# Four neighbouring tokens per partition, the second batch's preparation later, and a reordered start in an attention and expert kernel

## The chip, the cores and the metric

The kernel runs on the eight cores of one Trainium2 chip, one expert and two batches on each core, with no exchange between them. The time is device time in microseconds of the slowest core; a profiled execution is read core by core. Engines are named as in the profile: PE is TensorE's matmuls, PEld its weight loads, DVE is VectorE, ACT ScalarE, POOL GpSimd, SP the engine that issues the DMAs.

## The reference, cut to what matters

For each batch, x is 512 tokens of 256 numbers; adj is a 512 by 512 matrix of booleans.

```
n = layernorm(x)
q, k, v = n @ Wq, n @ Wk, n @ Wv              # four heads of 64
sim = q @ k.T / 8;  sim = where(adj, sim, -max)
x = x + softmax(sim) @ v @ Wo + bo
xf = layernorm(x)
a = (layernorm(xf) * g + b) @ attn_w.T + attn_b + xf
h = gelu(a @ fc1.T + fc1_b)                   # 1024 wide, the core's expert
x = x + gelu((h @ fc2.T + fc2_b) @ next_w.T + next_b)
```

Attention doesn't depend on the order in which the tokens stand, as long as x's rows, both sides of adj and the output's rows use one and the same order.

## The kernel before

A core works on its two batches in 128-row tiles. Tokens are spread over the 128 partitions, `QT` = 4 token tiles per batch; token t*128+p lies on partition p in tile t. All products are made from a high and a low part in fp32r: ScalarE copies a value into its high part, VectorE (or GpSimd) subtracts that from the original and writes the low part, TensorE multiplies high by high, high by low and low by high.

The order of every engine is written out by hand. Each engine first runs a list of steps (`PE_START`, `ACT_START`, `DVE_START`, `POOL_START`) and then a loop over 55 slots; `..._STEPS` says which steps stand at which place of a slot. The loop itself carries one attention tile per slot, for 32 tiles (2 batches x 4 heads x 4 token tiles): in slot s TensorE makes score product s+3 (two matmuls, L626 and L627, `scores`) and transposes the probabilities of tile s-3 (L637, `prob_transposes`); VectorE inverts the sum of tile s-1, masks and takes the maximum of tile s+2 (L1007, `mask_and_max`), and makes the low part of the transposed tile s-4; ScalarE makes the exponentials of tile s and the high part of tile s-4; GpSimd divides tile s-1 (L1169) in most slots. The two score banks alternate, so score product g waits until mask g-2 is done. A step that is placed at (s, place) stands between these, in its engine's order, and an engine never runs ahead of a step that waits.

The steps that matter here:

- SP loads, in this order: x of batch 0 in two halves, the first part of w_qkv (q and k of heads 0 and 1), adj of batch 0, x of batch 1 in two halves, parts 2 and 3 of w_qkv, and the rest. The load of w_fc1 into the buffer that w_qkv used waits for all three low parts of w_qkv (L499).
- `x_stats` (L935, the statistics of two token tiles, `stats1`) and `normalise_x` (L949, `normx`, writes `normed`) on VectorE, with GpSimd's `x_roots` (`roots1`) between them; then TensorE transposes two token tiles (`xT`, L546), ScalarE makes the high part (`x_hi`, L768, step `x`) and VectorE the low part (step `x`).
- `wqkv_high` (L763, ScalarE) and `wqkv_low` (L921, VectorE) split one part of w_qkv.
- The first q and k products (`first_qk_products`) are made in two halves of columns, each behind the low part of its half of xT.
- `make_masks` (L1156, GpSimd) turns adj's bytes into bf16 masks, 4 tiles a batch; `add_b_o` (L1148, step `xbo`) adds b_o to x's rows.
- `fc1` on GpSimd splits a quarter of w_fc1, high part and low part (L1126).

The elementwise instructions are recorded at the line of their helper: L761 is any high part on ScalarE, L919 any low part on VectorE, L946 a normalisation, L929 and L932 statistics.

## Time and profile before

| what | us |
|---|---|
| median of 3 runs (lowest, highest) | 168.92 (168.75, 169.38) |
| profiled execution: span of the slowest core | 167.8 |
| what the median has above that span | 1.1 |
| spans of the eight cores | 164.2 to 167.8 |
| busy on the slowest core: PE, DVE, ACT, POOL | 157.8, 115.7, 108.2, 71.2 |

For the profiled execution the profile gives the spans of the cores, from the first to the last instruction, and no device time beside them; so the third line of the table sets the median of the runs against the span. A busy PE is not PE at its peak, as matmuls are pipelined. The granted clock is a share of TensorE's full 2.4 GHz: 0.50 is its lower level, 1.2 GHz. In the timeline a row with x2 or x4 is that many instructions merged.

### The profile page before, as it was taken

The numbers are of one execution on the slowest core, as the hardware profiler recorded it, in microseconds if no ns is written. First come the engines' busy times: TensorE is split into PE (matmuls) and PEld (weight loads), VectorE is DVE, ScalarE is ACT, GpSimd is POOL, SyncE is SP. The second block draws the span as 40 slices with busy tenths as digits, with TensorE's granted clock in tenths as the row PEclk, the third lists the DMA queues.
The fourth block names the chain that finished last, engine by engine and source line by source line (L and its number), as shares of the span: only waits on it lengthen the run. The fifth ranks groups of instructions, "written<-read, shape, count | busy, mean of one in ns | idle before, by whom it ended". The sixth has DMA issues, their size and how long they took to land.

```text
span 167.8 us, 2362 instructions; the slowest of 8 cores (164.2 to 167.8 us)
## 1 busy us (share of the span) xinstructions
PE 157.8 (94%) x752; PEld 116.2 (69%) x752; DVE 115.7 (69%) x271; ACT 108.2 (64%) x213; POOL 71.2 (42%) x85
## 2 busy tenths in 40 slices
PE   7768799999999999999998899999999999999992
PEld 2257365777666766678766678888978788888872
DVE  1678997588789798999999994544885742532123
ACT  3215767699798999999684979837035527961131
POOL 1474988276785598657172456005360000000000
PEclk9978955899999999999999999999999999999999
DMA  4897170000000016000000000000000010000003
GB/s 116 232 282 153 12 240 4 0 0 4 0 0 0 0 45 210 0 0 4 0 0 0 0 0 0 6 0 0 2 0 4 0 62 32 4 0 31 0 0 125
DMA packets 6510, 6.58 MB, mean 39 GB/s; under 512 B 481, under 2 KB 6242, under 8 KB 6498
## 3 DMA queue, kind: packets, MB, share of 16 engines
q1 hardware_dynamic: 6498, 6.43, 13.7%
q8 instruction: 6, 0.10, 0.2%
q14 instruction: 6, 0.05, 0.1%
HBM read 5.38 MB, written 1.05 MB: 38 GB/s over the span
## 4 chain that ended last, share of the span: by engine, by line
PE 72%; ACT 8%; DVE 6%; DMA 5%; POOL 4%; issue 3%; SPq 2%; DVEq 0%; POOLq 0%
PE work_ps L518 28%; PE pT_ps L637 7%; PE score_ps L693 7%; PE pT_ps L693 7%; PE score_ps L627 6%; DMA w_raw<-in_w_qkv 5%; PE score_ps L626 4%; PE work_ps L710 3%; PE o_ps L652 3%; PE o_ps L651 3%; ACT qk L761 2%; ACT pT_hi L761 2%; ACT probs L794 2%; PE work_ps L722 1%; POOL x_rows L1153 1%
## 5 line engine op out<-in xcount | busy, mean ns | idle before, releaser
L1169 POOL TENSOR_TENSOR probs<-probs,inv_total 128x512 f32<-128x512 f32 x26 | 27.1, 1046 | 18.3 <-DVE inv_total L1014 18.3
L919 DVE TENSOR_TENSOR pT_lo<-pT_ps,pT_hi 128x512 fp32r<-128x512 f32 x32 | 21.9, 684 | 4.6 <-ACT pT_hi L761 4.5
L1007 DVE CUSTOM_DVE_ANT_0 probs<-score_ps,mask 128x512 f32<-128x512 f32 x32 | 21.7, 681 | 3.2 <-PE score_ps L627 2.8
L794 ACT ACTIVATE probs<-probs,shift 128x512 f32<-128x512 f32 x32 | 22.9, 715 | 0.9 <-DVE shift L1007 0.8
L637 PE MATMUL pT_ps<-ident,probs 128*128 128x128 f32 x128 | 20.6, 284 | 1.7 <-DVE pT_lo L919 1.7
L761 ACT ACTIVATE pT_hi<-pT_ps 128x512 fp32r<-128x512 f32 x32 | 18.9, 592 | 4.9 <-PE pT_ps L637 4.6
L919 DVE TENSOR_TENSOR wqkv_split<-hid,qk 128x512 fp32r<-128x512 f32 x16 | 12.2, 765 | 14.3 <-ACT qk L761 14.3
L637 PEld LDWEIGHTS pT_ps<-ident,probs 128*128 128x128 f32 x128 | 13.7, 140 | 8.9 <-issue 6.8
L627 PE MATMUL score_ps<-wqkv_split,qk 64*128 64x512 f32 x32 | 16.8, 524 | 0.0
L761 ACT ACTIVATE qk<-work_ps 64x512 fp32r<-64x512 f32 x24 | 14.2, 592 | 3.9 <-PE work_ps L518 3.4
L853 ACT ACTIVATE hid<-work_ps,cols 128x512 f32<-128x512 f32 x16 | 10.9, 683 | 8.2 <-PE work_ps L518 7.9
L626 PE MATMUL score_ps<-qk 128*128 128x512 f32 x32 | 15.3, 479 | 0.9 <-DVE shift L1007 0.5
L518 PE MATMUL work_ps<-xT_hi,wqkv_split 128*128 128x512 f32 (+1 forms) x40 | 13.9, 414 | 0.8 <-DVE xT_lo L919 0.8
L651 PE MATMUL o_ps<-pT_hi,v_cat 128*128 128x512 f32 x32 | 13.2, 413 | 0.0
L518 PE MATMUL work_ps<-aT_hi,fc_hi 128*128 128x512 f32 x32 | 12.8, 401 | 0.0
L627 PEld LDWEIGHTS score_ps<-wqkv_split,qk 64*128 64x128 f32 x32 | 6.2, 192 | 9.6 <-issue 9.6
L518 PE MATMUL work_ps<-aT_hi,fc_lo 128*128 128x512 f32 x32 | 12.7, 396 | 0.0
L652 PE MATMUL o_ps<-pT_lo,v_cat 128*128 128x512 f32 x32 | 12.7, 396 | 0.0
L518 PE MATMUL work_ps<-aT_lo,fc_hi 128*128 128x512 f32 x32 | 12.6, 395 | 0.0
L1126 POOL TENSOR_TENSOR oT_lo<-o_f,oT_hi 128x512 fp32r<-128x512 f32 x4 | 5.5, 1386 | 16.7 <-ACT oT_hi L761 16.7
L1126 POOL TENSOR_TENSOR fc_lo<-w_raw,fc_hi 128x512 fp32r<-128x512 f32 x8 | 10.6, 1328 | 0.6
L518 PEld LDWEIGHTS work_ps<-xT_hi,wqkv_split 128*128 128x128 f32 x40 | 8.6, 229 | 2.9 <-DVE xT_lo L919 1.3
(118 smaller groups left out, 365.0 us busy)
## 6 DMA issues: line engine op xcount, KB each, us to landing
w_raw<-in_w_fc SPq DMA_DIRECT2D x2, 1024.0 KB, 5.6
x_rows<-in_x SPq DMA_DIRECT2D x4, 256.0 KB, 5.8
w_raw<-in_w_qkv SPq DMA_DIRECT2D x3, 256.0 KB, 7.4
hid<-in_w_sq SPq DMA_DIRECT2D x1, 768.0 KB, 8.1
adj_words<-in_adj SPq DMA_DIRECT2D x2, 256.0 KB, 6.3
out<-mask SPq DMA_DIRECT2D x4, 128.0 KB, 1.7
out<-n_rows SPq DMA_DIRECT2D x4, 128.0 KB, 1.8
bo_rows<-in_b_o SPq DMA_DIRECT2D x1, 128.0 KB, 7.5
```

The lines of the kernel that those rows point to most:

```text
L518: last = mm(ps, lhs[a](c), rhs[b](c), start=(i == 0), stop=(i == len(passes) - 1))
L626: mm(score_ps[g % 2][:], q_stack[:, h, tile], k_stack[:, h, :], start=True, stop=False)
L627: mm(score_ps[g % 2][:], q_stack[own, h, tile], k_lo[own, h // 2, :], start=False, stop=True).then_inc(scores_ready, 1)
L637: last = nc.tensor.transpose(ps[:, c * P:(c + 1) * P], probs[:, g % RING, c * P:(c + 1) * P], ident[:])
L651: mm(o_ps[:], v_cat[:, c, h, :], pT_hi[:, head % 2, c, :], start=(c == 0), stop=False)
L652: last = mm(o_ps[:], v_cat[:, c, h, :], pT_lo[:, head % 2, c, :], start=False, stop=(c == QT - 1))
L693: last = mm(fc2_ps[b][c_out][:], w[:, j, c_out * P:(c_out + 1) * P], h[:, j, :], start=(j == 0 and i == 0), stop=(j == HC - 1 and i == 2))
L761: A(dst, src, ACT.Copy).then_inc(done, 1)
L794: A(probs[:, i, :], probs[:, i, :], ACT.Exp, bias=shift[:, i:i + 1], scale=-1.0, accum_out=total[:, i:i + 1]).then_inc(exp_done, 1)
L919: V.tensor_tensor(dst, src, f32(hi), ALU.subtract).then_inc(done, 1)
L1007: V.tensor_tensor_reduce(out=probs[:, i, :], in0=score_ps[g % 2][:], in1=mask[:, b, t, :], scale=-SCALE, scalar=3.0e38, op0=ALU.add, op1=A ...
L1169: G.tensor_tensor(probs[:, i, :], probs[:, i, :], inv_total[:, i:i + 1].broadcast_to([P, TOKENS]), ALU.mult).then_inc(probs_done["pool"], 1)
```

## The change

- Partition p holds tokens 4p to 4p+3 of a batch instead of tokens p, 128+p, 256+p and 384+p. That holds for the loads of x and adj and for the stores. Adj's columns stay in their order in SBUF, so `make_masks` reads them with a stride of four bytes and writes the mask with its columns in the kernel's token order.
- SP issues x of batch 1 behind parts 2 and 3 of w_qkv instead of ahead of them.
- ScalarE makes the high part of xT's second half before the second part of w_qkv, and the third part of w_qkv after the k and q of head 1.
- VectorE normalises both halves of batch 0 before w_qkv's first low part. The third low part of w_qkv goes to slot 1, the statistics of batch 1 to slots 1 and 2, its normalisations to slots 5 and 6.
- GpSimd makes the roots of batch 1 in slots 2 and 3, its masks in slot 8, its addition of b_o in slot 12; the first fc1 step goes from slot 2 to slot 3, and batch 0's addition of b_o stays in slot 0.

```diff
@@ -85,9 +85,9 @@
     (35, 0): [('nextb', 1, 0), ('nextb', 1, 1), ('nextb', 1, 2), ('next', 1, 3)],
     (47, 2): [('nextb', 1, 3)],
 }
-ACT_START = [('wqkv', 0, 0), ('x', 0, 0), ('wqkv', 0, 1), ('x', 0, 1), ('k', 0, 0), ('q', 0, 0)]
+ACT_START = [('wqkv', 0, 0), ('x', 0, 0), ('x', 0, 1), ('wqkv', 0, 1), ('k', 0, 0), ('q', 0, 0)]
 ACT_STEPS = {
-    (0, 0): [('wqkv', 0, 2), ('k', 0, 1), ('q', 0, 1)],
+    (0, 0): [('k', 0, 1), ('q', 0, 1), ('wqkv', 0, 2)],
     (0, 3): [('q', 0, 2)],
     (1, 0): [('q', 0, 3)],
     (2, 2): [('k', 0, 2)],
@@ -146,13 +146,17 @@
     (54, 0): [('z', 1, 3)],
 }
 DVE_START = [
-    ('stats1', 0, 0), ('stats1', 0, 1), ('normx', 0, 0), ('wqkv', 0, 0), ('normx', 0, 1), ('x', 0, 0),
-    ('stats1', 1, 0), ('x', 0, 1), ('stats1', 1, 1), ('wqkv', 0, 1), ('normx', 1, 0), ('k', 0, 0),
-    ('q', 0, 0), ('wqkv', 0, 2),
+    ('stats1', 0, 0), ('stats1', 0, 1), ('normx', 0, 0), ('normx', 0, 1), ('wqkv', 0, 0), ('x', 0, 0),
+    ('x', 0, 1), ('wqkv', 0, 1), ('k', 0, 0), ('q', 0, 0),
 ]
 DVE_STEPS = {
-    (0, 0): [('q', 0, 1), ('normx', 1, 1)],
+    (0, 0): [('q', 0, 1)],
     (0, 3): [('k', 0, 1)],
+    (1, 0): [('wqkv', 0, 2)],
+    (1, 2): [('stats1', 1, 0)],
+    (2, 1): [('stats1', 1, 1)],
+    (5, 2): [('normx', 1, 0)],
+    (6, 2): [('normx', 1, 1)],
     (1, 3): [('q', 0, 2)],
     (3, 0): [('k', 0, 2)],
     (3, 2): [('q', 0, 3)],
@@ -215,9 +219,12 @@
 }
 POOL_START = [('roots1', 0, 0), ('roots1', 0, 1)]
 POOL_STEPS = {
-    (0, 0): [('masks', 0, 0), ('roots1', 1, 0), ('roots1', 1, 1), ('xbo', 0, 0)],
-    (0, 1): [('masks', 1, 0), ('xbo', 1, 0)],
-    (2, 0): [('fc1', 0, 0)],
+    (0, 0): [('masks', 0, 0)],
+    (0, 1): [('xbo', 0, 0)],
+    (2, 0): [('roots1', 1, 0)],
+    (3, 0): [('roots1', 1, 1), ('fc1', 0, 0)],
+    (8, 1): [('masks', 1, 0)],
+    (12, 1): [('xbo', 1, 0)],
     (6, 1): [('fc1', 0, 1)],
     (10, 1): [('fc1', 0, 2)],
     (11, 1): [('wsq', 0, 0)],
@@ -471,9 +478,9 @@
 
         @block.sync
         def _(sp):
-            x_d = x.rearrange("b (t p) d -> b p t d", p=P)
-            adj_d = adj.rearrange("b (t p) k -> b p t k", p=P)
-            out_d = out.rearrange("b (t p) d -> b p t d", p=P)
+            x_d = x.rearrange("b (p t) d -> b p t d", t=QT)
+            adj_d = adj.rearrange("b (p t) k -> b p t k", t=QT)
+            out_d = out.rearrange("b (p t) d -> b p t d", t=QT)
             wqkv_d = w_qkv.rearrange("(c p) n -> p c n", p=P)
             def load_x(b):
                 for i in range(2):
@@ -487,9 +494,9 @@
             load_x(0)
             load_wqkv(0)
             sp.dma_start(adj_words[:, 0], adj_d[0]).then_inc(adj_in[0], 16)
-            load_x(1)
             load_wqkv(1)
             load_wqkv(2)
+            load_x(1)
             sp.dma_start(cols[:], columns).then_inc(cols_in, 16)
             sp.dma_start(w_raw_sq, w_sq.rearrange("w (c p) n -> p w c n", p=P)).then_inc(wsq_in, 16)
             sp.dma_start(bo_rows[:], b_o.partition_broadcast(P)).then_inc(bo_in, 16)
@@ -1160,7 +1167,8 @@
                     pool.wait_ge(scores_ready, 1)
                 wait_alone(pool, adj_in[b], 16, pool_passed)
                 for t in range(QT):
-                    G.tensor_scalar(mask[:, b, t, :], adj_u8[:, b, t, :], -1.0, -MASKED, ALU.add,
+                    G.tensor_scalar(mask[:, b, t, :].rearrange("q (t p) -> q t p", t=QT),
+                                    adj_u8[:, b, t, :].rearrange("q (p t) -> q t p", t=QT), -1.0, -MASKED, ALU.add,
                                     ALU.mult).then_inc(mask_done, 1)
 
             def divide(g):
```

## Rows read from the trace of the kernel before

**Rows 1.** List of cores: span, mean granted TensorE clock
```profile
core 0: 167.8 us, clock 0.959
...
core 7: 164.2 us, clock 0.987
```

**Rows 2.** Busy by stretch, core 0: PE, PEld, DVE, ACT, POOL, clock, DMA share, GB/s
```profile
20.00:31.00 11.00, 11.00 (x27) 6.79 (x27) 9.19 (x23) 6.91 (x15) 8.62 (x9) 0.54 0.36 98
```

**Rows 3.** Busy by stretch, core 7, same columns
```profile
20.00:31.00 11.00, 10.56 (x51) 7.01 (x51) 10.59 (x30) 10.37 (x23) 9.29 (x10) 1.00 0.32 98
```

**Rows 4.** Timeline of TensorE, core 0: start us, us, what [idle before <- releaser]
```profile
13.97 0.39 PE L518 MATMUL work_ps<-xT_hi,wqkv_split 128*128 128x256 f32 x1 [0.54 <-DVE xT_lo L919]
...
17.69 0.49 PE L626 MATMUL score_ps<-qk 128*128 128x512 f32 x1 [0.39 <-DVE qk L919]
...
40.05 0.48 PE L626 MATMUL score_ps<-qk 128*128 128x512 f32 x1
```

**Rows 5.** Timeline of TensorE, core 7
```profile
14.17 0.39 PE L518 MATMUL work_ps<-xT_hi,wqkv_split 128*128 128x256 f32 x1 [1.26 <-DVE xT_lo L919]
...
17.88 0.49 PE L626 MATMUL score_ps<-qk 128*128 128x512 f32 x1 [0.37 <-DVE qk L919]
...
18.74 0.50 PE L626 MATMUL score_ps<-qk 128*128 128x512 f32 x1
...
20.20 0.50 PE L626 MATMUL score_ps<-qk 128*128 128x512 f32 x1 [0.53 <-DVE shift L1007]
...
27.08 0.39 PE L626 MATMUL score_ps<-qk 128*128 128x512 f32 x1
...
34.26 0.48 PE L626 MATMUL score_ps<-qk 128*128 128x512 f32 x1
...
36.40 0.48 PE L626 MATMUL score_ps<-qk 128*128 128x512 f32 x1
```

**Rows 6.** Timeline of ScalarE, core 7
```profile
12.28 0.63 ACT L761 ACTIVATE wqkv_split<-w_raw 128x512 fp32r<-128x512 f32 x1 [3.89 <-DMA w_raw<-in_w_qkv]
```

**Rows 7.** Timeline of VectorE, core 7
```profile
14.03 0.74 DVE L929 BATCH_NORM_STATS2 stats<-x_rows 128x6 f32<-128x256 f32 x2
...
15.09 0.66 DVE L919 TENSOR_TENSOR wqkv_split<-w_raw,wqkv_split 128x512 fp32r<-128x512 f32 x1
...
15.66 0.73 DVE L946 TENSOR_SCALAR normed<-x_rows,moments,rstd 128x256 f32<-128x256 f32 x2
...
17.86 1.68 DVE L919 TENSOR_TENSOR wqkv_split<-w_raw,wqkv_split 128x512 fp32r<-128x512 f32 x1
...
19.46 0.68 DVE L1007 CUSTOM_DVE_ANT_0 probs<-score_ps,mask 128x512 f32<-128x512 f32 x1
...
25.98 0.68 DVE L1007 CUSTOM_DVE_ANT_0 probs<-score_ps,mask 128x512 f32<-128x512 f32 x1
...
33.36 0.08 DVE L1007 DVE_READ_ACCUMULATOR2_ANT shift<- 128x1 f32 x1
```

**Rows 8.** Timeline of GpSimd, core 7
```profile
10.38 2.36 POOL L1163 TENSOR_SCALAR mask<-adj_words 128x512 bf16<-128x512 uint8 x4 [2.78 <-DMA adj_words<-in_adj]
...
16.61 2.37 POOL L1153 TENSOR_TENSOR x_rows<-x_rows,bo_rows 128x1024 f32<-128x1024 f32 x1
```

**Rows 9.** Timelines of VectorE and GpSimd, core 0, from 87 us
```profile
88.27 1.44 DVE L946 TENSOR_SCALAR normed<-x_rows,moments,rstd 128x256 f32<-128x256 f32 x2
...
88.44 1.13 POOL L1169 TENSOR_TENSOR probs<-probs,inv_total 128x512 f32<-128x512 f32 x1 [0.92 <-DVE inv_total L1014]
```

**Rows 10.** Timelines of GpSimd and TensorE, core 0, 40 to 50 us
```profile
41.97 1.04 POOL L1169 TENSOR_TENSOR probs<-probs,inv_total 128x512 f32<-128x512 f32 x1 [1.50 <-DVE inv_total L1014]
...
49.23 0.66 PE L637 MATMUL pT_ps<-ident,probs 128*128 128x128 f32 x4
```

**Rows 11.** The page of core 0: costliest groups, and DMA issues (us to landing)
```profile
L1126 POOL TENSOR_TENSOR fc_lo<-w_raw,fc_hi 128x512 fp32r<-128x512 f32 x8 | 10.6, 1328 | 0.6
...
w_raw<-in_w_fc SPq DMA_DIRECT2D x2, 1024.0 KB, 5.6
```

## The prediction

> **What bounds the kernel now.** Read the list of cores first [rows 1]: core 0 ends at 167.8 us with the lowest granted clock, core 7 at 164.2. Then the busy times by stretch: from 20 to 31 us TensorE was granted 0.54 on core 0, mostly its lower level of 1.2 GHz, and was busy all the time [rows 2]; on core 7 it had 1.00, 2.4 GHz, and there VectorE was busy 10.59 of 11 us and TensorE 10.56 [rows 3]. Then TensorE's instructions in order of time. I number the score products 0 to 31. On core 0 product 0 starts at 17.69 and product 11 at 40.05 [rows 4]; on core 7 at 17.88 and 36.40 [rows 5]. After product 11 both cores need the same: 167.8 - 40.05 = 127.75 and 164.2 - 36.40 = 127.8. So the cores differ only before product 11, and what the change does is read from when it starts there. Two things set that: when product 0 starts, and who is late between 0 and 11. At full clock those eleven steps take 18.5 us and both TensorE and VectorE are full; on core 0 they take 22.4, and TensorE alone is the bound.
>
> The sum is made against the profiled execution, whose span of 167.8 us is its slowest core. The median of the runs shown, 168.92, lies 1.1 above; I carry that 1.1.
>
> **Part 1, the earlier second half of xT: a gain.** On core 7 TensorE has idled 1.26 us when the product with xT's second half begins at 14.17 [rows 5]. ScalarE had waited 3.89 us for the second part of w_qkv, until 12.28 [rows 6], and the high part of xT's second half is queued behind that, though its transposes had long been done. In the new order the high part comes at once and the products of both halves run back to back. VectorE's low parts also start about 0.3 us earlier, since w_qkv's low part goes behind both normalisations. Core 7: 1.26 + 0.3, and some 0.1 more from ScalarE's now being free: 1.7 us. On core 0 the pause is 0.54 [rows 4], and the start 0.5 us earlier falls where its clock is still full: 1.1 us. The load of that part now stands two transfers (512 KB) earlier, so it should land near 10 to 11 us, ahead of its use.
>
> **Part 2, a lighter queue before the first mask: a gain.** On core 7 the first mask on VectorE starts at 19.46 behind the low part of w_qkv's third part, which took 1.68 us from 17.86 where the same form took 0.66 at 15.09 [rows 7]; GpSimd was then on its 2.37 us addition of b_o [rows 8]. That step moves to slot 1. The first mask then follows product 0 directly, 0.87 behind it, and product 2 no longer waits: it started at 20.20, where two products of 0.86 each (17.88 to 18.74) would give 19.60 [rows 5]. Gain 0.6 us more up to product 2. The addition of b_o may now stand beside low parts that read PSUM; beside it those took 0.69, so I price that at nothing.
>
> **Part 3, work put between the masks: a loss.** VectorE gets, in slots 1 to 6: w_qkv's low part 0.66; two blocks of statistics, each 1.06 (14.03 to 15.09); one normalisation of 0.73 (15.66) [rows 7]. Together 3.5 us. The other normalisation only moves inside this stretch, to its end. On core 7, by VectorE's order: product 0 at 17.88 - 1.7 = 16.2, first mask 17.05. From the first mask to the place of the last moved step took 33.36 - 19.46 = 13.9 [rows 7]; add 3.5, and 0.25 for the second mask, which now waits for its product: 34.7. The transposes of xT's second half for batch 1 wait there, and products 10 and 11 are queued behind them on TensorE.
>
> The price of a normalisation beside a division on GpSimd is uncertain. Alone it is 0.73; at 88.27 two halves took 1.44 while a division ran from 88.44 [rows 9]. So between 0 and 0.7 each. I take 0.4 for both, as GpSimd starts a division right after the reciprocal and the normalisation stands two steps later. The Trainium skill (SBUF — State Buffer, Who interferes with whom) says that a tensor_scalar in a two-port mode and a GpSimd instruction lock each other out for a whole instruction. By that rule, with both struck, the sum would be 1.0 us longer than mine; the trace's two rows agree with it.
>
> So the last normalisation ends at 35.1, the remaining transposes at 35.35, and from product 10 to 11 it is 36.40 - 34.26 = 2.14 as before [rows 5]: product 11 at 37.5, 1.1 us later than now. Core 7 would end at 165.3. At full clock, then, parts 1 and 2 are more than given back, because VectorE had no free time to give.
>
> On core 0 the same order gives product 0 at 16.6 and product 11 at 37.9 instead of 40.05: 165.65. If its low stretch from 20.8 stays, TensorE is the bound and hides all of part 3; then just 1.1 + 0.6 = 1.7 is gained: 38.35, span 166.1.
>
> **Parts with one answer.** The masks of batch 0 are read at a stride of four bytes. At 0.6 us a tile now they end before 13 on core 7 [rows 8], against a first use near 17; even at three times that each comes before its own use. Those of batch 1 now run on GpSimd in slot 8, between divisions 7 and 8: 2.5 us. Division 8 started at 41.97 and took 1.04, its transposes only come at 49.23 [rows 10], so 6.2 us of slack cover it; b_o's addition in slot 12 (2.4) falls in a like gap. A stride would have to make a mask three times as long to show. The load of w_fc1 is released by w_qkv's last low part, now near 21.4 instead of 19.5, and lands 5.6 later [rows 11], at 27; GpSimd splits it ahead of division 2, a high part and a low part of 1.33 [rows 11], some 2.3 in all, and divides in 1.04: 30.4, against transposes 2 in slot 5, near 31. That cover is thin, and a load that lands 1 us later than this makes TensorE wait for it. Statistics' roots on GpSimd wait in slots 2 and 3 for VectorE, ahead of divisions 1 and 2, by which time the same steps are the later ones anyway. The four-token layout makes adj's rows 2 KB instead of 512 B and x's 2 KB instead of 1 KB; no load but the first ones is waited for, and I take nothing. Stores keep 1 KB rows.
>
> **Forecast.** The slowest core ends at 166.1, with its low stretch where it was: 166.1 + 1.1 = 167.2 us. Its own range is 165.9 to 167.9: no core in a low stretch below, a little more blocking above. Chance 0.48.
>
> **Rivals.**
> Rival A, the slower one: a new low stretch behind a new pause. Product 6 waits for the fifth mask, which ended at 26.6 [rows 7]. It is now 2.4 earlier by the first mask, less 0.73 for the normalisation gone, plus 2.8 and 0.25: 26.5, while TensorE comes to it at 24.9 (6.9 us behind product 2, as now). That is a pause of 1.6 us, three times the 0.53 that stood ahead of core 0's present stretch. If the clock falls at 27.6 for as long as it did there (10.2 us), 5.1 of the remaining 8.7 us of work up to product 11 (27.08 to 36.40 is 9.3 [rows 5]) are done by 37.8, and product 11 starts at 41.3: 169.1, so 170.2. It decides from about 7 us at the lower level; shorter ones hide in VectorE's lateness. Against it: core 7 passed the present 0.5 us pause at its full clock [rows 3, 5], and the matmuls around the new one are denser. Chance 0.20, 169.8 to 170.7.
> Rival B: such a stretch of 6.8 us on the slowest core: by the same sum product 11 at 39.7, 167.4, so 168.5, no difference to be told. Chance 0.15.
> Rival C: both normalisations blocked by divisions at the full 0.7. That is 1.0 more on a core that VectorE bounds: 166.6 on core 0, so 167.7. Chance 0.07.
> Rival D: VectorE's added work costs about half (waits on ScalarE hide some of it) and no core falls to the lower level. Core 0's 165.65 less 1.5, 164.2, so 165.3. Chance 0.08.
> Rival E: a strided mask takes over three times as long on GpSimd, division 8 is late, 169 or more. Chance 0.02: no row shows a strided read on GpSimd, for or against, and threefold is far.
>
> **Numbers.** A measurement of this kernel tells 0.5% (0.85 us) from no change. Faster by more than that (under 168.1) hold the forecast, C, D: 0.63. Within: B, with a little of the forecast's upper edge: 0.16. Slower (over 169.8): A and E: 0.21. The range takes in D below and the middle of A above: 165.3 to 170.2.
>
> **What would show it.** Right: ScalarE's high part of xT's second half near 9.5, before its wait for w_qkv; product 0 at 15 to 16.7; first mask under 1 us behind it; VectorE without a pause from there to slot 7, TensorE with one of 1 to 2 us before product 6 and a shorter one before the transposes of batch 1; product 11 at 37 to 38.5; 127.8 us after it. Wrong: product 11 at or before 36.4 on a core at full clock (part 3 overpriced); one past 40 (rival A); a division waited for by TensorE in slots 5 to 11; more than 127.8 us behind product 11.

## The result, and the profile after

The forecast was 167.2 us and faster. The changed kernel took 171.03 us (median of 4 runs, 170.81 to 172.46), beside 168.83 us for the kernel before on the same chip: 1.0152 times as long, 95% interval 1.0097 to 1.0208. It is slower, outside the range of the prediction. In some executions the cores of one die, or single cores, are clearly slower than in the others; such executions count in the medians, and not in the ratios, the spans and the clocks given below. Lines of the changed kernel stand 7 or 8 later than those of before: score products L633 and L634, low parts L926, normalisations L953, masks on VectorE L1014, masks on GpSimd L1170.

First the list of cores of the profiled execution of the changed kernel:

```profile
core 1: 169.2 us, clock 0.970
core 2: 166.7 us, clock 0.980
...
core 7: 166.9 us, clock 0.980
```

Core 0 of before was alone at 167.8 and core 7 at 164.2 [rows 1]; now the shortest of the eight takes 166.7. The loss is no accident of one core: core 7 has it in full, so it is read there. TensorE's timeline, core 7, changed kernel:

```profile
16.87 0.49 PE L633 MATMUL score_ps<-qk 128*128 128x512 f32 x1 [0.63 <-DVE qk L926]
...
27.96 0.50 PE L633 MATMUL score_ps<-qk 128*128 128x512 f32 x1 [1.18 <-DVE shift L1014]
...
33.88 0.67 PE L561 MATMUL work_ps<-ident,normed 128*128 128x128 f32 x4 [0.48 <-DVE normed L953]
...
36.14 0.96 PE L561 MATMUL work_ps<-ident,normed 128*128 128x128 f32 x4 [0.34 <-DVE normed L953]
...
39.00 0.48 PE L633 MATMUL score_ps<-qk 128*128 128x512 f32 x1
```

Product 0 starts 17.88 - 16.87 = 1.0 us earlier than before, product 11 39.00 - 36.40 = 2.6 us later [rows 5]; from the one to the other it is 22.1 us in place of 18.5. Behind product 11 it is 166.9 - 39.00 = 127.9 us, as before. TensorE's three pauses behind product 0 all end on VectorE. VectorE's timeline on that core (the last column is its own idle time and what ended it):

```profile
8.40 1.10 DVE L926 TENSOR_TENSOR wqkv_split<-w_raw,wqkv_split 128x512 fp32r<-128x512 f32 x1
9.42 1.28 DVE L926 TENSOR_TENSOR xT_lo<-work_ps,xT_hi 128x512 fp32r<-128x512 f32 x2
10.62 1.06 DVE L926 TENSOR_TENSOR wqkv_split<-w_raw,wqkv_split 128x512 fp32r<-128x512 f32 x1
15.41 0.68 DVE L926 TENSOR_TENSOR wqkv_split<-work_ps,qk 64x512 fp32r<-64x512 f32 x1 [3.74 <-ACT qk L768]
...
17.99 0.69 DVE L1014 CUSTOM_DVE_ANT_0 probs<-score_ps,mask 128x512 f32<-128x512 f32 x1 [1.18 <-PE score_ps L634]
...
21.75 0.69 DVE L926 TENSOR_TENSOR wqkv_split<-w_raw,wqkv_split 128x512 fp32r<-128x512 f32 x1
...
23.17 0.75 DVE L936 BATCH_NORM_STATS2 stats<-x_rows 128x6 f32<-128x256 f32 x2
...
25.66 0.74 DVE L936 BATCH_NORM_STATS2 stats<-x_rows 128x6 f32<-128x256 f32 x2
26.98 0.25 DVE L939 BATCH_NORM_AGGREGATE moments<-stats 128x2 f32<-128x6 f32 x2 [0.58 <-DVE stats L936]
...
33.33 0.73 DVE L953 TENSOR_SCALAR normed<-x_rows,moments,rstd 128x256 f32<-128x256 f32 x2
...
35.24 1.37 DVE L953 TENSOR_SCALAR normed<-x_rows,moments,rstd 128x256 f32<-128x256 f32 x2
```

The preparation that used to fill VectorE's time ahead of product 0 left a hole of 3.74 us there and now takes 1.17 (23.17 to 24.34), 1.54 (25.66 to 27.20), 0.73 and 1.37 us between masks. GpSimd's rows of the same core:

```profile
8.30 2.84 POOL L1170 TENSOR_SCALAR mask<-adj_words 128x512 bf16<-128x512 uint8 x4 [0.59 <-DMA adj_words<-in_adj]
...
34.81 1.04 POOL L1177 TENSOR_TENSOR probs<-probs,inv_total 128x512 f32<-128x512 f32 x1 [1.44 <-DVE inv_total L1021]
...
40.35 2.36 POOL L1170 TENSOR_SCALAR mask<-adj_words 128x512 bf16<-128x512 uint8 x4
42.68 2.04 POOL L1177 TENSOR_TENSOR probs<-probs,inv_total 128x512 f32<-128x512 f32 x2
```

The second batch's strided masks take 2.36 us, as the masks of before [rows 8], and delay nothing. But those of the first batch begin at 8.30 in place of 10.38: they took 2.84 us, and the two low parts of w_qkv beside them 1.10 and 1.06.

### The profile page after: what moved, and what is told of

The parts are those of the page before. It is cut to its first block, busy times and chain, and to the rows that moved or that the text cites. A ratio compares the mean times of both kernels' runs of the same rounds, so it can differ in the third digit from the quotient of the medians.

```text
span 169.2 us, 2362 instructions; the slowest of 8 cores (166.7 to 169.2 us)
## 1 busy us (share of the span) xinstructions
PE 156.1 (92%) x752; PEld 115.1 (68%) x752; DVE 115.4 (68%) x271; ACT 108.7 (64%) x213; POOL 70.8 (42%) x85
## 4 chain that ended last, share of the span: by engine, by line
PE 65%; DVE 15%; ACT 8%; issue 6%; DMA 3%; POOL 1%; SPq 0%; DVEq 0%; POOLq 0%
PE work_ps L525 26%; PE score_ps L700 7%; PE pT_ps L700 6%; PE pT_ps L644 6%; PE score_ps L634 4%; PE work_ps L717 3%; DMA x_rows<-in_x 3%; ACT qk L768 3%; PE score_ps L633 3%; PE o_ps L659 3%; PE o_ps L658 3%; DVE normed L953 3%; DVE wqkv_split L926 2%; ACT pT_hi L768 2%; DVE probs L1014 2%
## 5 line engine op out<-in xcount | busy, mean ns | idle before, releaser
L1177 POOL TENSOR_TENSOR probs<-probs,inv_total 128x512 f32<-128x512 f32 x26 | 26.9, 1044 | 17.1 <-DVE inv_total L1021 17.1
L926 DVE TENSOR_TENSOR pT_lo<-pT_ps,pT_hi 128x512 fp32r<-128x512 f32 x32 | 21.9, 683 | 3.3 <-ACT pT_hi L768 3.2
L801 ACT ACTIVATE probs<-probs,shift 128x512 f32<-128x512 f32 x32 | 22.9, 715 | 0.9 <-DVE shift L1014 0.8
L1014 DVE CUSTOM_DVE_ANT_0 probs<-score_ps,mask 128x512 f32<-128x512 f32 x32 | 21.8, 680 | 2.0 <-PE score_ps L634 1.5
L926 DVE TENSOR_TENSOR wqkv_split<-hid,qk 128x512 fp32r<-128x512 f32 x16 | 12.2, 766 | 14.3 <-ACT qk L768 14.3
L633 PE MATMUL score_ps<-qk 128*128 128x512 f32 x32 | 14.7, 458 | 2.0 <-DVE shift L1014 1.2
L634 PE MATMUL score_ps<-wqkv_split,qk 64*128 64x512 f32 x32 | 16.2, 505 | 0.0
L634 PEld LDWEIGHTS score_ps<-wqkv_split,qk 64*128 64x128 f32 x32 | 6.0, 186 | 9.0 <-issue 9.0
```

Source lines behind the costliest of these rows:

```text
L633: mm(score_ps[g % 2][:], q_stack[:, h, tile], k_stack[:, h, :], start=True, stop=False)
L634: mm(score_ps[g % 2][:], q_stack[own, h, tile], k_lo[own, h // 2, :], start=False, stop=True).then_inc(scores_ready, 1)
L801: A(probs[:, i, :], probs[:, i, :], ACT.Exp, bias=shift[:, i:i + 1], scale=-1.0, accum_out=total[:, i:i + 1]).then_inc(exp_done, 1)
L926: V.tensor_tensor(dst, src, f32(hi), ALU.subtract).then_inc(done, 1)
L1014: V.tensor_tensor_reduce(out=probs[:, i, :], in0=score_ps[g % 2][:], in1=mask[:, b, t, :], scale=-SCALE, scalar=3.0e38, op0=ALU.add, op1=A ...
L1177: G.tensor_tensor(probs[:, i, :], probs[:, i, :], inv_total[:, i:i + 1].broadcast_to([P, TOKENS]), ALU.mult).then_inc(probs_done["pool"], 1)
```

## The experiments

One profiled execution shows one draw of the clock, so each run is also read by all its cores: "mean span" is the mean over the eight cores and the executions, "slowest" the mean of the slowest core's span, "clock" the mean granted clock. A version that ran once has no ratio. The kernel before ran beside each, on the same chip; the mean span of one execution of it lay between 164.2 and 165.7, so a difference of under half a microsecond says little where a version ran once. Each change is named by its part in the prediction.

| run | us | ratio to before (95%) | mean span | slowest | clock |
|---|---|---|---|---|---|
| before | 168.3 to 168.9 | 1 | 164.8 | 166.4 | 0.978 |
| changed | 171.03 | 1.015 (1.010, 1.021) | 167.6 | 169.6 | 0.972 |
| e1 layout alone | 168.59 | 1.001 (0.996, 1.005) | 164.8 | 166.4 | 0.975 |
| e14 part 3 alone | 170.76 | 1.014 (1.009, 1.020) | 167.7 | 168.8 | 0.972 |
| e15 part 1 alone | 169.58 | 1.007 (1.004, 1.011) | 165.5 | 167.8 | 0.971 |
| e2 part 3 undone | 168.64 | 1.003 (0.999, 1.008) | 165.1 | 166.9 | 0.976 |
| e8 its statistics undone | 169.35 | ran once | 166.1 | 167.6 | 0.976 |
| e3 part 1 undone but for VectorE | 171.19 | ran once | 167.6 | 169.5 | 0.972 |
| e7 w_fc1 later | 172.35 | ran once | 168.2 | 170.6 | 0.968 |
| e4 masks later | 169.73 | ran once | 166.0 | 168.0 | 0.973 |
| e11 two filler matmuls | 170.66 | 1.012 (1.007, 1.017) | 166.4 | 168.4 | 0.973 |
| e6 before, masks later | 172.11 | 1.021 (1.013, 1.030) | 169.1 | 170.1 | 0.957 |
| e12 the same, roots first | 171.16 | 1.013 (1.006, 1.020) | 167.4 | 169.2 | 0.968 |
| e5 = e2 + e4 + w_fc1's part | 168.62 | 1.002 (0.998, 1.006) | 165.1 | 166.9 | 0.974 |
| e9 preparation behind q | 169.81 | 1.009 (1.005, 1.012) | 166.1 | 168.0 | 0.970 |
| e10 = e9 + e11 | 170.03 | 1.010 (1.005, 1.015) | 166.0 | 167.8 | 0.973 |
| e13 preparation split | 168.22 | 0.998 (0.994, 1.002) | 164.2 | 166.0 | 0.979 |
| e16 b_o at the third mask | 170.79 | 1.013 (1.007, 1.018) | 166.5 | 168.5 | 0.970 |
| e17 b_o behind division 0 | 168.04 | 1.001 (0.997, 1.005) | 164.7 | 166.2 | 0.977 |

### Which part makes the loss: e1, e2, e3, e14, e15, e8

**e1_layout_only**: the kernel before with "b (p t) d" and the strided masks.

> The kernel before with the four-token layout alone. My theory (VectorE's added work between the masks is the loss) says the layout is innocent: product 11 starts within 0.5 us of the kernel before on a core at full clock (36.4), span 164 to 165 there, time 168.8 within 0.5%; adj lands earlier, near 8.3 instead of 10.3, and the first low part of w_qkv on VectorE gets slower (about 1.1 us instead of 0.7) beside the masks. Rival (strided masks or the 2 KB rows cost the time): a mask over 0.6 us per tile, or product 11 at 38 or later, time near 171.

The time stays: 1.0007 (0.996 to 1.005). Adj does land earlier (the masks begin at 7.5 to 9.5 us, on core 7 at 9.48 for 10.38), but what runs beside the masks is another operation than expected: a normalisation took 1.32 us for 0.73 on most cores, the low part of w_qkv stayed at 0.69. In this order that costs nothing in the end. So the layout alone is neither the loss nor a gain.

**e2_batch1_prep_early**: the changed kernel with
```
DVE_START: ... ('wqkv',0,1), +('stats1',1,0), +('stats1',1,1), +('normx',1,0), ('k',0,0), ('q',0,0), +('normx',1,1)
DVE_STEPS: -(1,2) stats1, -(2,1) stats1, -(5,2) normx, -(6,2) normx;  POOL: roots1 back to (0,0)
```

> The changed kernel with batch 1's statistics and normalisations (and roots) put back ahead of the first mask, where VectorE now idles 3.7 us waiting for k's high part. My theory: of the four added blocks only w_qkv's low part stays between the masks, so product 6 comes without the 1.2 us pause, product 11 at 35.0 to 35.8 on a core with product 0 at 16.9, span 162.9 to 163.7 there, and the time of the slowest core near 168 or less, 2% under the changed kernel. Rival (the clock or DMA order lost the time, not the work): product 11 stays at 38.5 to 39 and the time near 171.

2.4 of the 2.7 us of mean span came back, but less than expected: product 11 at 36.7 to 37.4 on six cores, 38.5 and 39.8 on the other two (35.0 to 35.8 was expected on the quiet ones). The next wait, on cores 0, 3, 4 and 6, is the one that the prediction named as thin cover. GpSimd's and then TensorE's timeline, core 0 of this run:

```profile
29.08 0.61 POOL L1189 CAST fc_hi<-w_raw 128x512 fp32r<-128x512 f32 x1 [4.86 <-DMA w_raw<-in_w_fc]
...
31.02 4.04 POOL L1173 TENSOR_TENSOR probs<-probs,inv_total 128x512 f32<-128x512 f32 x4
...
32.11 0.66 PE L640 MATMUL pT_ps<-ident,probs 128*128 128x128 f32 x4 [1.09 <-POOL probs L1173]
```

Four divisions stood behind a step that waited 4.86 us for w_fc1, and TensorE waited 1.09 us for the first of them. In the changed kernel VectorE's lateness covers this.

**e14_only_prep_late**: the kernel before with those four steps (two of statistics, two normalisations), the roots, w_fc1's first part and b_o's second addition at the changed kernel's slots. The last low part of w_qkv, which the prediction counts in part 3 too, stays ahead of the first mask.

> The kernel before with part 3 of the change alone: statistics, roots and normalisations of the second batch and its xbo at the slots of the changed kernel; loads, order of ScalarE, layout and the second batch's masks as before. Theory (the whole loss is this part, about 3.5 us of VectorE's time between products 0 and 11): the interval from product 0 to product 11 is 21.8 to 22.6 us on quiet cores (before 18.5, changed 22.1), mean span 166.8 to 168.3 us (before 164.8, changed 167.6), device time 170 to 172 us. Rival (the loss needs the earlier start too, as TensorE then runs dry): interval under 20.5 us, 169 us or less.

The time is the changed kernel's, within their intervals. TensorE's timeline, core 6:

```profile
17.41 0.49 PE L632 MATMUL score_ps<-qk 128*128 128x512 f32 x1 [0.62 <-DVE qk L925]
...
27.88 0.50 PE L632 MATMUL score_ps<-qk 128*128 128x512 f32 x1 [2.09 <-DVE shift L1013]
...
38.91 0.48 PE L632 MATMUL score_ps<-qk 128*128 128x512 f32 x1
```

21.5 us from product 0 to 11 on this core (a shade under the 21.8 expected), with a pause of 2.09 us before product 6. The changed kernel's 22.1 is more by 0.6, about the 0.69 of the low part that did not move here. The statistics and normalisations between the masks alone make a loss as large as the whole one.

**e8_only_norms_late**: e2's edit for the statistics and roots, the normalisations left late.

> The changed kernel with the second batch's statistics and roots back ahead of the first mask, and its two normalisations left between the later masks. Theory (each piece costs what it takes of VectorE while VectorE bounds the products): statistics took 1.17 and 1.54 us between the masks and normalisations 0.73 and 1.37 us, so product 6 comes at about 25.3 to 26.0 us and product 11 at 37.0 to 37.8 us on quiet cores (changed kernel 38.6 to 39.1 us), with the pause before the transposes of product 2 kept; the remaining gap to the run with both back (37.1 to 37.8 us) is small, because that pause comes with the load of w_fc1 and not with the normalisations. Rival (the statistics were absorbed by a pause that another wait would make anyway): product 11 at 38.5 us or later.

Product 11 came at 37.4 to 37.7 on cores 1, 2, 6 and 7. Statistics between the masks cost 1.5 us of mean span (the changed kernel against e8), normalisations 1.0 (e8 against e2); e8 ran once, so these are sizes and no more.

**e3_start_order_undone**: the changed kernel with ScalarE's first steps and the loads in the order of before; VectorE's order stays.

> The changed kernel with the old order of ScalarE's start and the old order of the loads (x of batch 1 ahead of w_qkv's second part). If part 1 was worth its measured 1.0 us, product 0 moves from 16.9 back to 17.7 to 18 on undisturbed cores and product 11 from 39.0 to about 40. Rival: it is worth nothing, since VectorE bounds the stretch anyway: product 11 stays at 39.0.

Mean span 167.6, as with the new start. The expected return of product 0 to 17.7 and later did not come: over the eight cores it is at 17.3 on average, in the changed kernel at 17.1, in the kernel before at 18.0. So what ScalarE's order gains, which the prediction priced first, does not show beside the spread of the cores; VectorE's shorter queue ahead of product 0 stays the likelier source, by this one execution.

**e15_only_start_order**: the kernel before with part 1 alone.
```
ACT_START: ('x',0,1) before ('wqkv',0,1);  SP: load_x(1) behind load_wqkv(2)
DVE_START: ... ('x',0,0), ('x',0,1), ('wqkv',0,1), ('stats1',1,0), ('stats1',1,1), ('normx',1,0), ('k',0,0) ...
```

> The kernel before with part 1 of the change alone: xT's second half ahead of w_qkv's second part on ScalarE and VectorE, w_qkv's parts loaded ahead of the second batch's x, the second batch's statistics and first normalisation still ahead of k's low part. Theory (part 1 is worth what product 0 showed, about 1 us on a quiet core, but not more than VectorE's backlog lets through): product 0 at 16.6 to 17.8 us, product 11 0 to 1.0 us earlier than before (36.4 to 37.2), device time 167.3 to 168.3 us. Rival (no gain, since the preparation that stood between the low parts of xT now stands in a block ahead of k): product 0 at 17.7 to 18.7 us, 168 to 169 us.

Product 0 came at 16.1 to 17.0 us on seven cores: part 1 does what it says, and the kernel is slower for it, 1.007. On core 2, VectorE, GpSimd and TensorE:

```profile
16.52 1.86 DVE L919 TENSOR_TENSOR wqkv_split<-w_raw,wqkv_split 128x512 fp32r<-128x512 f32 x1
18.31 0.68 DVE L1007 CUSTOM_DVE_ANT_0 probs<-score_ps,mask 128x512 f32<-128x512 f32 x1
...
15.46 2.37 POOL L1153 TENSOR_TENSOR x_rows<-x_rows,bo_rows 128x1024 f32<-128x1024 f32 x1 [0.23 <-DMA bo_rows<-in_b_o]
...
16.55 0.49 PE L626 MATMUL score_ps<-qk 128*128 128x512 f32 x1 [0.63 <-DVE qk L919]
...
19.05 0.50 PE L626 MATMUL score_ps<-qk 128*128 128x512 f32 x1 [0.72 <-DVE shift L1007]
```

The low part still stands ahead of the first mask and still meets b_o's addition, so product 2 waits, and more cores show a low clock: 27% of all are at or under a mean of 0.96, of the kernel before 5%. Seven of the eight traced cores fall to 1.2 GHz between 17 and 21 us, for 3 us or longer; of the kernel before three do so by 22 us. Neither of my two theories had that.

### The 0.58 us inside the statistics: e7

**e7_fc1_load_late**: SP waits for `masked_done` 6 ahead of w_fc1's load; its first two parts on GpSimd at (6,1) and (8,0).

> The changed kernel with w_fc1's load released behind the sixth mask operation (about 28.5 us) in place of w_qkv's last low part (24.7 us), and its first part on GpSimd at slot 6, the second at slot 8. Theory (VectorE's 0.57 us of idle before the second tile's aggregates, on all cores at 26.98 us, is a fetch of its next instructions queued behind the 1 MB load): the idle is under 0.15 us here, and product 6 comes 0.4 to 0.6 us earlier than on the same quiet cores of the changed kernel (27.6 to 28.3 us). Rival (the idle belongs to the statistics themselves, or to a wait between them): it stays at 0.57 us at the same place. Either way product 11 may gain up to 0.6 us more, as divisions 2 and 3 no longer stand behind the load.

My theory fell. VectorE, core 7, and the windows of that core (last column GB/s):

```profile
24.74 0.74 DVE L938 BATCH_NORM_STATS2 stats<-x_rows 128x6 f32<-128x256 f32 x2
26.06 0.25 DVE L941 BATCH_NORM_AGGREGATE moments<-stats 128x2 f32<-128x6 f32 x2 [0.58 <-DVE stats L938]
```

```profile
24.00:26.00 2.00, 1.86 (x13) 1.49 (x12) 1.42 (x5) 1.79 (x5) 0.86 (x1) 1.00 0.00 0
```

No byte moves up to 26.00, and the 0.56 to 0.58 us stay, on every core and in e14 (0.56) too. The first of the two blocks has 0.14 us there (23.92 to 24.06 on core 7 of the changed kernel), and both have 0.14 to 0.15 where they ran ahead of product 0 (e5, e9). What they are stays open.

The 172.35 us of this version have another cause. TensorE, core 4, products 6 and 11:

```profile
29.96 0.80 PE L635 MATMUL score_ps<-qk 128*128 128x512 f32 x1 [2.11 <-DVE shift L1016]
...
42.63 0.48 PE L635 MATMUL score_ps<-qk 128*128 128x512 f32 x1
```

Behind the pause of 2.11 us the granted clock was 0.50 from 30 to 36 us, VectorE then waited for TensorE, and product 0 to 11 took 23.75 us. Cores 0, 2, 3 and 5 show the same (23.7 us). That is rival A of the prediction, in a kernel that is the changed one but for w_fc1.

### The port and the first stage: e4, e6, e12, e5, e11

**e4_masks_behind_xT**: in `make_masks`, for b == 0, `pool.wait_ge(xT_lo_done, 2)`.

> The changed kernel with GpSimd's masks of batch 0 held until VectorE's second low part of xT is done. Theory: masks and VectorE's two-input subtractions block each other; then the first low part of w_qkv takes 0.69 instead of 1.10, the first q and k product starts 0.4 us earlier (9.8 instead of 10.24) and product 0 some 0.2 to 0.4 earlier. Rival: VectorE is slow there for another reason, and nothing moves.

VectorE, then GpSimd and TensorE, core 7:

```profile
8.10 0.69 DVE L926 TENSOR_TENSOR wqkv_split<-w_raw,wqkv_split 128x512 fp32r<-128x512 f32 x1 [0.27 <-ACT wqkv_split L768]
...
9.91 0.68 DVE L926 TENSOR_TENSOR wqkv_split<-w_raw,wqkv_split 128x512 fp32r<-128x512 f32 x1
...
10.21 2.60 POOL L1172 TENSOR_SCALAR mask<-adj_words 128x512 bf16<-128x512 uint8 x4 [3.16 <-DVE xT_lo L926]
...
14.65 0.51 PE L633 MATMUL score_ps<-qk 128*128 128x512 f32 x1 [0.62 <-DVE qk L926]
...
37.14 0.48 PE L633 MATMUL score_ps<-qk 128*128 128x512 f32 x1
```

Low parts of w_qkv: 0.69 and 0.68 in place of 1.10 and 1.06. Product 0 is 2.2 us earlier than in the changed kernel, which is more than those 0.8: the granted clock of this core is 1.00 from 8 to 16 us, and was 0.50 from 11 to 13. Theory and port agree in the low parts; the size of the gain was not foreseen (0.2 to 0.4). Most of it is kept by product 11 (39.00 to 37.14), as VectorE bounds what lies between. How much of it is the port's and how much the clock's, this run does not separate.

**e6_before_late_masks** is that wait in the kernel before, **e12_before_roots_then_masks** the same with `('roots1',1,0)` ahead of the masks.

> The kernel before with one wait more: GpSimd's masks of both batches' first call wait for the last low part of the first batch's xT. Nothing of the change is in it. Theory (the mask work beside VectorE's two-input subtractions slows the start in the kernel before too, though less, as it begins at 10.38 us there and at 8.30 us after the change): low parts of xT and w_qkv of 0.66 to 0.75 us each where the trace of before has up to 1.1 us; product 0 earlier by 0.5 to 1.0 us on quiet cores (before: 17.1 to 18.7 us); 167.3 to 168.3 us. Rival (the wait gains as much here as on the changed kernel, so it has nothing to do with the new order): product 0 at or under 16.5 us, 166.5 us or less. Rival (the second batch's masks, now later, hold up its own work): same time or slower.

> The kernel before with GpSimd's masks of the first batch behind xT's last low part and the second batch's first roots ahead of them, so that VectorE's normalisation does not wait for roots behind the masks, as it did for 2.18 us in the run before with that wait. Theory (the 171 to 172 us of that run was this wait, and no law that late masks are bad): product 0 back at 17.5 to 18.7 us and 168 to 169 us, as before. Rival (late masks gain here as on the changed kernel): product 0 at or under 17 us, 167.5 us or less. Rival (masks this late are themselves what is waited for): VectorE idles ahead of the first mask for GpSimd, and 169.5 us or more.

Both slower. In e6 VectorE's first normalisation of batch 1 stood ahead of k's low part and waited 2.18 us for roots that stood behind the masks; I had overlooked that queue. In e12 that wait is gone and product 0 is back at 17.5 to 18.7, but product 2 starts 3.1 us behind it on all cores, where it was 2.3 on core 7 of before [rows 5]. VectorE, core 4:

```profile
17.83 2.50 DVE L919 TENSOR_TENSOR wqkv_split<-w_raw,wqkv_split 128x512 fp32r<-128x512 f32 x1
```

The late masks push b_o's addition on GpSimd to 17.40, just ahead of this low part, and it takes 2.50 us in place of 1.68 [rows 7] before the first mask can begin. None of the three expectations had that.

**e5_early_prep_late_masks**: e2, e4, and `('fc1',0,0)` from (3,0) to (5,0).

> The changed kernel with three edits together: the second batch's statistics, reciprocal roots and normalisations back ahead of the first mask (as in the run before with that edit), GpSimd's masks of the first batch behind the last low part of xT (as in the run before with that edit), and the first part of w_fc1 on GpSimd at slot 5 in place of slot 3, so that divisions 2 and 3 do not stand behind its load. Theory (the loss is VectorE's work between the masks, the first stage is slowed by the masks that the new layout brings forward, and the late load of w_fc1 is the next stall): product 0 at 14.6 to 15.5 us and product 11 at 34.5 to 36.0 us on cores without a low-clock stretch in the open; no wait for probs of over 0.5 us before the transposes of product 2; device time 164.5 to 167.5 us, ratio to before 0.975 to 0.995. Rival (the two early edits do not add, since the two pieces of work fill the same idle time of VectorE ahead of the first mask): product 0 at 16 us or later, product 11 at 36.5 us or later, 168 us. Rival (the slowest core's low-clock stretch sets the time): product 11 at or under 36 us on most cores, and yet one core at or over 39 us, 168 us or more.

The edits do not add: product 11 at 35.1 on the best core, mean span as in e2. The late masks push the roots back, and the normalisations with them: on core 2 the first waited 0.65 us for its roots, and the second took 1.70 us beside b_o's addition.

**e11_after_warm**: `PE_START`: two `('warm',0,..)` ahead of `('qk',0,0)`, in the changed kernel.

> The changed kernel with the same two throw-away matmuls and nothing else. Theory (VectorE bounds products 0 to 11 in the changed kernel, 22.1 us from the one to the other on quiet cores, so that what product 0 gains is kept): product 0 earlier by 1 to 2 us on the cores that escape the low clock at the start, and product 11 as much earlier; 169 to 170.5 us. Rival (as above, the low clock stays or moves): 171 us, as the changed kernel.

Product 0 at 14.4 to 14.7 on four cores and at 17.6 to 18.3 on the others. On three of the four product 11 comes at 36.6 to 36.9, 2 us and more ahead of the changed kernel's core 7: with VectorE as the bound, what product 0 gains is kept. Mean span and slowest core are each 1.2 us less than in the changed kernel; the interval of the ratio (1.007 to 1.017) still overlaps with the changed kernel's (1.010 to 1.021).

### Can the earlier start be kept: e9, e10, e13, e16, e17

All have the preparation early, late masks and the late part of w_fc1.

**e9_early_prep_behind_q**: both normalisations behind q's low part. **e10_e9_and_warm**: e9 with e11's edit.

> The run with early preparation and late masks again, with one order changed: both normalisations of the second batch stand behind the low parts of k and q in place of one ahead of them. In that run VectorE waited 0.65 us for the roots that stood behind the masks on GpSimd, and 0.74 us of normalisation stood ahead of k's low part (quiet core: 14.18). Theory (the statistics fit the idle time of VectorE that the late masks leave at 11 to 14 us, the normalisations that between q's low part and the first mask): product 0 at 15.0 to 16.0 us where the first qk products run at the full clock and 16.3 to 17.0 us where not, product 11 at 34.0 to 35.2 us on quiet cores, mean span of all cores 163.5 to 164.5 us (before 164.9 us), device time 166.5 to 168.0 us. Rival (what is won ahead of product 0 comes back as low-clock stretches or as pauses behind it): the interval from product 0 to product 11 grows to 20 us or more on most cores, mean span 165 us, device time 168.5 us.

> The run above with two throw-away matmuls of 512 columns (as the nine at the start) between xT's transposes and the first qk products, where TensorE waits 1.3 us for xT's low part. Theory (the low clock at 10 to 13.5 us follows from that pause): the granted clock is 1.00 from 9 to 14 us on most cores, the first half of the qk products takes 0.40 us a piece in place of 0.63, product 0 comes at 14.6 to 15.5 us, and the time falls by 0.5 to 1.5 us. Rival (the clock falls whatever is put into that pause, or falls later instead): the low stretch stays at 10 to 13.5 us or moves to 16 to 24 us, where product 11 comes no earlier; same time within 0.5 us.

The rival held both times. On core 2 of e9 product 0 is at 15.88, but the two normalisations ran beside b_o's addition and took 2.27 us, the first mask came at 18.05 and product 2 at 18.79 behind a pause of 1.12; then the clock is 0.50 from 20 to 22 us.

**e13_prep_split_xbo_late**: `('normx',1,0)` behind q, `('normx',1,1)` at (0,0), and b_o's addition waits for the first mask.

> The run with the early preparation behind q's low part again, with its two normalisations split around product 0's mask (one ahead of it, one behind q's next low part) and GpSimd's addition of b_o to the first batch's rows held until the first mask, so that it no longer runs beside the normalisations, which took 2.27 us there in place of 1.47 us. Theory (in that run the normalisations held the first mask up, TensorE paused and the clock fell behind the pause): first mask 1.0 to 1.5 us after product 0, product 2 at 17.0 to 18.0 us where product 0 is at 15 to 16 us (18.8 us there), mean span 164.0 to 165.2 us, device time 167 to 168.5 us. Rival (a low-clock stretch behind product 2 comes whatever the order, when product 0 is early): the interval from product 0 to product 11 stays at 20 to 22.7 us, mean span at or over 165.8 us, device time 169 to 170 us.

Mean span and time came as expected: 164.2, the best of all, with core 3 at 162.1 and clock 1.000. As a time it is not to be told from before (0.994 to 1.002).

**e16_xbo_behind_third_mask**: the addition waits for the third mask. **e17_xbo_behind_division0**: it stands at (2,0) without a wait.

> The run with the preparation split around product 0's mask, with one number changed: GpSimd's addition of b_o waits for the third mask in place of the first. There the second normalisation began beside it and took 1.38 us (cores 1, 3 and 6) in place of 0.74 us. Theory (the shared port makes the difference, and VectorE bounds these products): that normalisation takes 0.74 us, product 4 and product 11 come 0.5 to 0.7 us earlier on quiet cores (there product 0 to product 11 19.5 us), mean span 163.5 to 164.0 us, device time 167.3 to 168.0 us, ratio 0.991 to 0.997. Rival (the addition, now from 19.5 to 22 us, meets w_qkv's last low part or holds up the division of product 1, which waits at 21.8 us): interval as there or longer, 168.2 us or more.

> The same kernel again, with GpSimd's addition of b_o behind its division of product 0 (about 22.8 us) in place of a wait for a mask: from there VectorE has only masks and low parts that read PSUM, which took 0.69 us beside GpSimd's work in the last run, while w_qkv's third low part took 2.29 us beside this addition and made TensorE pause for 2.5 us before product 5. Theory (port and pause explain the 170.8 us of the last run): second normalisation 0.74 us, w_qkv's third low part 0.69 us, product 0 to product 11 in 18.7 to 19.3 us on cores without a low-clock stretch in the open (before 18.5, last run 20.5), mean span 163.3 to 164.3 us, device time 167.0 to 168.3 us. Rival (the low clock that follows from the early start sets the time, not the port): mean span at or over 165 us, 169 us or more. Rival (the addition now holds up the division of product 2): a wait for probs before the transposes of product 2.

Each place meets something else. VectorE beside GpSimd, core 0 of e16, and TensorE behind them:

```profile
20.75 2.29 DVE L922 TENSOR_TENSOR wqkv_split<-w_raw,wqkv_split 128x512 fp32r<-128x512 f32 x1
...
20.13 2.36 POOL L1157 TENSOR_TENSOR x_rows<-x_rows,bo_rows 128x1024 f32<-128x1024 f32 x1 [4.60 <-issue]
...
23.90 0.50 PE L629 MATMUL score_ps<-qk 128*128 128x512 f32 x1 [2.19 <-DVE shift L1010]
```

And core 1 of e17:

```profile
22.63 2.08 DVE L1022 TENSOR_SCALAR probs<-probs,inv_total 128x512 f32<-128x512 f32 x1
...
22.03 2.39 POOL L1156 TENSOR_TENSOR x_rows<-x_rows,bo_rows 128x1024 f32<-128x1024 f32 x1
```

The second normalisation took 0.74 in both, as expected; then w_qkv's third low part paid in e16 (2.29 for 0.69), and VectorE's own division in e17 (2.08 for 0.49), which I had not counted among its operations. From product 0 to 11 e17 took 20.3 us on five cores and 21.9 to 22.0 on three; 18.7 to 19.3 was expected. No version beat the kernel before by more than can be measured.

## Why the prediction was wrong

**The mechanism of part 3 was right and its size nearly.** The forecast had VectorE between the masks 3.5 us longer and 21.3 us from product 0 to 11 on core 7; it was 22.1. Of the 0.8, 0.6 is the statistics, 1.17 and 1.54 us where 1.06 each was taken, most of it the pause of 0.58 inside the second; the blocked normalisation cost 0.64 where 0.4 was taken for both.

**Part 1 was too large.** 1.7 us forecast, 1.0 measured. The missing 0.7 lies in the first stage: the earlier load of adj set GpSimd's masks beside w_qkv's low parts (e4: 0.8 us of VectorE), and the first q and k product began at 10.24, in e4 at 9.54. That this is all of it was not shown. "The load lands earlier, I take nothing" left out whom the freed engine then runs beside. And part 1 by itself is no gain (e15).

**Part 2** came out in kind and two thirds of its size: the third low part took 0.69 in slot 1, and product 2 follows product 0 by 1.88 us in place of 2.32, 0.4 of the 0.6 us. The first mask came 1.12 us behind product 0, where 0.87 was taken.

**The step that failed the sign** is the one on the slowest core: "if its low stretch from 20.8 stays, TensorE is the bound and hides all of part 3". It took core 0's fate for the kernel's, and let its product 0 start at 16.6. The low stretch hides part 3 only on a core that has it there. In the trace of before the three cores that started latest (cores 1, 2 and 4, product 0 at 18.29 to 18.73) took 18.2 to 18.6 us to product 11, and the one that took 22.4 (core 0) had started at 17.69. Now every core takes 22.1 to 22.9 us behind product 0, and one that starts late is the slowest. Core 1 of the changed kernel, windows (the granted clock is the third number from the end):

```profile
9.00:11.00 2.00, 1.05 (x4) 0.58 (x4) 1.91 (x3) 0.59 (x1) 1.92 (x5) 0.60 0.92 295
11.00:13.00 2.00, 0.99 (x5) 0.76 (x4) 2.00 (x4) 1.11 (x2) 1.00 (x1) 0.50 1.03 293
13.00:15.00 2.00, 2.00 (x12) 2.00 (x11) 0.32 (x1) 0.00 (x0) 0.00 (x0) 0.50 0.70 251
15.00:17.00 2.00, 2.00 (x14) 2.00 (x14) 0.00 (x0) 0.56 (x1) 1.83 (x1) 0.69 0.01 4
```

and its score products 0 and 11:

```profile
19.14 0.51 PE L633 MATMUL score_ps<-qk 128*128 128x512 f32 x1 [0.64 <-DVE qk L926]
...
41.26 0.48 PE L633 MATMUL score_ps<-qk 128*128 128x512 f32 x1
```

1.2 GHz for 6.8 us from about 9.4 (added up from the clocks of these rows), product 0 at 19.14, then VectorE's 22.1 us: 41.26, 1.2 us behind core 0 of before [rows 4]. Core 7's forecast, 165.3, was off by 1.6; the slowest core's, 166.1, by 3.1, of which 2.5 is product 0 at 19.14 for 16.6. Why this core fell to 1.2 GHz ahead of product 0, and the others for a shorter time, stays open.

**The 1.1 us carried from spans to times** was too small. In all the executions whose spans and times are both known, of the kernel before and of the changed one, the time is 1.7 to 1.8 us above the span of the same execution's slowest core (170.96 and 169.2 in the profiled one); the 1.1 set the median of three executions against the span of one. So 0.7 of the miss of 3.8 us is this term. It holds before and after alike and has no part in the sign.

**Rival A** gave a slower time by another road: a long low stretch behind a new pause before product 6. The pause came (1.18 us on core 7, 1.6 forecast). The long stretch did not come in the traced execution: seven cores had one of about 3 us ahead of the pause, between 20 and 27 us, and full clock behind it. Core 3 had none there and the longer pause; its window from 20 to 24 us (clock 1.00) and its products 0, 6 and 11:

```profile
20.00:24.00 4.00, 3.48 (x12) 1.95 (x11) 3.87 (x10) 3.88 (x9) 1.03 (x1) 1.00 0.00 0
...
17.23 0.50 PE L633 MATMUL score_ps<-qk 128*128 128x512 f32 x1
...
28.32 0.50 PE L633 MATMUL score_ps<-qk 128*128 128x512 f32 x1 [2.09 <-DVE shift L1014]
...
39.47 0.48 PE L633 MATMUL score_ps<-qk 128*128 128x512 f32 x1
```

A stretch of about 3 us at 1.2 GHz followed that pause, from 29.6 on, and hid as well. This core too takes 22.2 us, so the clock behind product 0 does not make the loss; VectorE does. In e7 the long stretch did come, on five cores, and cost each 1.6 us more. So rival A is a real second way to lose. (Its sum has a slip: with product 6 at 26.5 and the fall at 27.6, 8.2 of the 9.3 us are left and not 8.7, which gives 169.8 and not 170.2.) **Rival B's** 6.8 us at 1.2 GHz were met on core 1, but ahead of product 0, where they are not hidden. **Rival C's** blocking struck one of the two normalisations on core 7, and both on core 5 (1.52 and 1.36 us; 22.9 us from product 0 to 11). **Rival D** fell: no half of the added work hid. **Rival E** fell: a strided mask costs the same 0.59 us a tile, and the second batch's masks hid in slot 8 as forecast. What the runs add to rival C is how many operations of VectorE the port takes in. The Trainium skill (SBUF — State Buffer, Who interferes with whom) says that a VectorE instruction with two SBUF inputs contends with a GpSimd instruction that reads SBUF, and that one with a single SBUF input outside the two-port modes does not. The traces agree: low parts of w_qkv, both inputs in SBUF, took up to 2.77 us beside GpSimd (e15, core 1) and 0.69 alone, and those of q, k and xT, one input in PSUM, 0.64 to 0.71 in either case.

## What to carry to other kernels

Where a kernel is timed by its slowest core, sum the change for every way in which a core can be late, not for the core that was last in one trace: what one core's slow stretch hides, another pays. Work that has to be done once goes where its engine is idle anyway; here VectorE's hole ahead of the first product was free for it (e2), and the place between the masks cost its full length (e14). And before an operation is moved or a load sent earlier, list all that the other engine on the shared port does at the new time, its own divisions included.

## What was not expected of the hardware

- 0.56 to 0.58 us without work on VectorE between the second statistics and their aggregates, where they stand in slot 2 and not ahead of product 0, whatever the loads do (e7). Unexplained.
- A VectorE operation that begins during b_o's addition on GpSimd ends a fixed time behind the addition's end. For w_qkv's low part, 0.69 us alone, it is 0.55 us: in e16 20.75 + 2.29 = 23.04 against 20.13 + 2.36 = 22.49, and the same within 0.01 on all eight cores of e16 and of e12, where it took 2.3 and 2.5 us. For VectorE's division, 0.49 us alone, it is 0.3 us: 24.71 against 24.42 on core 1 of e17, and the same on the other seven. So the price is what is left of the other engine's operation, and a long one on GpSimd is dear just behind its start.
- A core that gets to product 0 earlier and then finds a pause before product 2 is often at 1.2 GHz soon after: the mean granted clock fell in e9 (0.970) and e15 (0.971), before it was 0.978. Not every pause does it: e17 made TensorE wait 0.9 to 1.1 us before product 6 on five cores and kept 0.977, and in e13 core 3 waited 1.14 us before product 4 and had 1.00 throughout. What part of the time is this clock and what the wait itself, these runs do not separate.
